# A four-direction scan: the order of three PSUM fills, and two directions' rows of y kept in DRAM

**Profile.** The page is one execution under the profiler, slowest core; times in us unless marked ns, Lnnn a source line. Parts: engine busy times, 40 slices in busy tenths (PEclk is TensorE's granted clock), DMA queues, the critical chain, the costliest instruction groups (busy, mean ns, idle before and its releaser), DMA issues. The chain is left out here.

```text
span 2829.5 us, 29669 instructions
## 1 busy us (share of the span) xinstructions
PE 2447.8 (87%) x8914; PEld 1280.0 (45%) x8914; DVE 2217.8 (78%) x5825; ACT 1787.3 (63%) x1674; POOL 1513.1 (53%) x955
## 2 busy tenths in 40 slices
PE   6699989899999999999999898999986886579996
PEld 4244444444444444444444444444443443269982
DVE  7388898888888888889888888889898479463336
ACT  2567677777777767777767777777764463513336
POOL 0257777667666666666666666776665266100001
PEclk9589999999999989999999999999998898779996
DMA  1000000000000000000000000000000110101110
GB/s 50 3 0 9 14 12 17 1 26 9 1 1 1 1 1 1 0 9 9 6 16 1 12 9 9 9 9 9 1 1 1 52 25 0 33 1 35 35 40 29
DMA packets 14469, 35.19 MB, mean 12 GB/s; under 512 B 3222, under 2 KB 9934, under 8 KB 13643
## 3 DMA queue, kind: packets, MB, share of 16 engines
q1 hardware_dynamic: 13682, 31.76, 4.0%
q0 software_dynamic: 464, 1.48, 0.2%
q10 hardware_dynamic: 168, 0.06, 0.0%
HBM read 27.82 MB, written 5.48 MB: 12 GB/s over the span
## 5 line engine op out<-in xcount | busy, mean ns | idle before, releaser
L455 PE MATMUL n_ps_sum<-n_hr,s_tri 128*128 128x384 f32 (+1 forms) x2432 | 1094.2, 548 | 140.8 <-DVE n_hr L711 140.8
L711 DVE SCALAR_TENSOR_TENSOR n_hr<-n_ps_sum,n_bcs,n_phi 128x192 f32<-128x192 f32 x2432 | 890.1, 405 | 260.1 <-PE n_ps_sum L455 254.5
L700 DVE SCALAR_TENSOR_TENSOR n_hr<-n_wgt,n_bcs,n_ps_m 127x192 f32<-127x192 f32 x2432 | 881.2, 401 | 0.1
L455 PEld LDWEIGHTS n_ps_sum<-n_hr,s_tri 128*128 128x128 f32 (+1 forms) x2432 | 393.3, 195 | 637.7 <-issue 428.0
L521 ACT ACTIVATE n_wgt<-n_ps_s,s_eps 127x1024 f32<-127x1024 f32 x456 | 491.6, 1112 | 191.6 <-PE n_ps_s L395 189.8
L595 POOL TENSOR_TENSOR n_quarter<-n_quarter,n_hr 127x768 f32<-127x768 f32 x152 | 275.5, 1812 | 589.5 <-DVE n_hr L711 586.9
L395 PE MATMUL n_ps_s<-s_adiag,n_cum 32*127 32x512 f32 x1824 | 492.3, 692 | 46.5 <-ACT n_phi L512 21.2
L505 ACT ACTIVATE n_phi<-n_ps_s 127x2048 f32<-127x2048 f32 x152 | 285.4, 1877 | 203.7 <-PE n_ps_s L395 202.4
L596 POOL TENSOR_TENSOR n_quarter<-n_quarter,n_hr 127x768 f32<-127x768 f32 x152 | 318.9, 2098 | 11.9
L592 POOL TENSOR_TENSOR n_quarter<-n_hr 127x768 f32<-127x768 f32 x152 | 275.9, 1815 | 64.9 <-DVE n_hr L711 56.3
L395 PEld LDWEIGHTS n_ps_s<-s_adiag,n_cum 32*127 32x127 f32 x1824 | 134.7, 195 | 310.3 <-issue 129.5
(11 more groups left out here) (220 smaller groups left out, 3097.9 us busy)
## 6 DMA issues: line engine op xcount, KB each, us to landing
s_tw<-in_tw SPq DMA_DIRECT2D x8, 648.0 KB, 4.9
n_xs<-n_xb SPq DMA_DIRECT2D x6, 576.0 KB, 2.8
p_ti<-in_ti SPq DMA_DIRECT2D x8, 432.0 KB, 4.0
n_xb<-n_xs SPq DMA_DIRECT2D x6, 571.5 KB, 4.1
s_low<-n_xs SPq DMA_DIRECT2D x4, 571.5 KB, 4.1
f_x<-in_x SPq DMA_DIRECT2D x2, 864.0 KB, 8.6
g_x<-in_x SPq DMA_DIRECT2D x2, 864.0 KB, 7.9
c_x<-in_x SPq DMA_DIRECT2D x2, 864.0 KB, 7.4
```

The source lines that it names most:

```text
L455: nc.tensor.matmul(ps_sum[:, g % 2, 0:2 * E], s.tri[0:rows, k % 2, :], hr[0:rows, b, n0:n0 + 2, :].rearrange("p n e -> p (n e)"), start=Tr ...
L700: ins = v_.scalar_tensor_tensor(hr[0:CH, b, n, :], wgt[0:CH, q % 2, n, :], bcs[0:CH, q % 3, n:n + 1], ps_m[0:CH, q % 2, 0:E], ALU.mult, AL ...
L711: ins = v_.scalar_tensor_tensor(hr[:, b, n, :], ps_sum[:, g % 2, i * E:(i + 1) * E], bcs[:, q % 3, N + n:N + n + 1], phi[:, q % 3, n, :], ...
```

**Timings so far.**

| | before |
|---|---|
| median of 3 runs | 2837.73 us |
| profiled execution, its time | 2831.31 us |
| its span | 2829.5 us |
| TensorE matmul, busy | 2447.8 us (87%) |
| VectorE, busy | 2217.8 us (78%) |
| ScalarE, busy | 1787.3 us (63%) |
| GpSimd, busy | 1513.1 us (53%) |
| mean of 16 DMA engines | 12 GB/s |
| granted clock of TensorE, 240 to 2170 us | 0.95 to 0.97 |

**Task.**

```python
xs = jnp.stack([xf, xf[..., ::-1], xt, xt[..., ::-1]], axis=1)
dbc = jnp.einsum('bkcl,krc->bkrl', xs, x_proj_w)
dlt, b, c = (dbc[:, :, :R], dbc[:, :, R:R + N], dbc[:, :, R + N:])
dlt = jnp.einsum('bkrl,kdr->bkdl', dlt, dt_proj_w) + dt_proj_b[None, :, :, None]
dlt = jax.nn.softplus(dlt)
dA = dlt[..., None] * A_log[None, :, :, None, :]
phi = jnp.exp(-jnp.cumsum(dA, axis=3))
dbx = dlt[..., None] * jnp.swapaxes(b, 2, 3)[:, :, None] * xs[..., None]
h = phi * jnp.cumsum(dbx / (phi + 1e-12), axis=3)
y = jnp.einsum('bkdln,bknl->bkdl', h, c) + Ds[None, :, :, None]
y1 = y[:, 0]
y2 = y[:, 1, :, ::-1]
y3 = jnp.swapaxes(y[:, 2].reshape(Bs, E, Ws, Hs), 2, 3).reshape(Bs, E, L)
y4 = jnp.swapaxes(y[:, 3, :, ::-1].reshape(Bs, E, Ws, Hs), 2, 3).reshape(Bs, E, L)
ys = (y1 + y2 + y3 + y4).reshape(Bs, E, Hs, Ws)
```

**Modification.** The rows of y of directions 0 and 2 are no longer turned back and added. SyncE writes each to DRAM and reads it back for the step of direction 1 or 3 at the same positions and image, where GpSimd adds it to that step's sums; only the rows of directions 1 and 3 are turned back and added. The third decay fill is issued one place earlier, ahead of the turn of dtx; a preparing fill comes after it and not before it, alone in its slot, and ScalarE takes it after the Sigmoid of the third part. Ahead of parts 0 and 1 TensorE waits once until all fills are taken, where it waited for one bank pair at a time. The copies to DRAM of the permuted input are issued in the same walk over the slots.

```diff
-        late = n > 0 and blocks[n - 1][2] == 2
-        for T, piece in ((f - 10 + late, ("rows", n)), (f - 9 + late, ("dt", n, 0)), (f - 8, ("dt", n, 1))):
-            prep_in.setdefault(T, []).append(piece)
+        prep_in[f - 9], prep_in[f - 8], prep_in[f - 7] = ("rows", n), ("dt", n, 0), ("dt", n, 1)
...
-        order = prep_in.get(T, []) + [(T + 1, 2)] * valid(T + 1)
+        order = [(T + 1, 2)] * valid(T + 1) + [prep_in[U] for U in (T,) if U in prep_in]
...
@@ sync
+                if valid(T - 1) and not joins(T - 1):
+                    k, c, b, _ = steps[T - 1]
+                    sp.wait_ge(y_row, T)
+                    sp.dma_start(ys[k // 2, c, b], ysl[0:CH, (T - 1) % 2, :]).then_inc(y_saved[(T - 1) % 2], 16)
+                if valid(T + 1) and joins(T + 1):
+                    k, c, b, _ = steps[T + 1]
+                    before = partner(T + 1)
+                    sp.wait_ge(y_saved[before % 2], 16 * like(before))
+                    sp.wait_ge(y_row, T)
+                    sp.dma_start(yin[0:CH, (T + 1) % 2, :], ys[k // 2, c, b]).then_inc(y_loaded[(T + 1) % 2], 16)
@@ tensor
+            def wait_both():
+                if fills >= 1:
+                    pe.wait_ge(taken, fills)
...
-                if q >= 3:
-                    pe.wait_ge(y_added, q - 2)
+                if q >= 3 and joins(q - 3):
+                    pe.wait_ge(y_added, joined(q - 3))
...
-                    if i == 0 and valid(T - 2):
+                    if i == 0 and valid(T - 2) and joins(T - 2):
                         turn_back(T - 2)
                     if i == 2 and valid(T + 1):
+                        decay_sums(T + 1, 2)
+                    if i == 3 and valid(T + 1):
                         turn_dtx(T + 1)
-                    if i == 3:
-                        for piece in prep_in.get(T, []):
...
-                    if i == 3 + (T in prep_in) and valid(T + 1):
-                        decay_sums(T + 1, 2)
+                    if i == 4 and T in prep_in:
...
                     if i == 6 and valid(T + 2):
+                        wait_both()
                         for j in first_two[T + 2]:
                             decay_sums(T + 2, j)
@@ scalar
-                for piece in prep_in.get(T, []):
...
                 if valid(q):
                     gate_of(q, 2).then_inc(gated, 1)
-                    decay_of_last(q).then_inc(taken, 1)
+                if T in prep_in:
...
+                if valid(q):
+                    decay_of_last(q).then_inc(taken, 1 + (T in prep_in))
...
@@ gpsimd, rest_of(q)
-                if q >= 2:
-                    pool.wait_ge(y_back, q - 1)
+                if joins(q):
+                    pool.wait_ge(y_loaded[q % 2], 16 * like(q))
+                    link(pool, pool_step, p_.tensor_tensor(x[:, 1], x[:, 1], yin[0:CH, q % 2, :], ALU.add))
+                if q >= 2 and joins(q - 2):
+                    pool.wait_ge(y_back, joined(q - 2))
+                elif q >= 2:
+                    pool.wait_ge(y_saved[q % 2], 16 * like(q - 2))
@@ vector, add_y(q)
-                dve.wait_ge(y_back, q + 1)
+                dve.wait_ge(y_back, joined(q))
...
-                    if k == 0:
+                    if k == 1:
                         ins = v_.tensor_scalar(out, row, dsum, None, ALU.add)
-                    elif k == 2:
+                    else:
                         ins = v_.tensor_copy(out, row)
-                    else:
-                        ins = v_.tensor_tensor(out, out, row, ALU.add)
...
-                    if i == 1 and valid(T - 2):
+                    if i == 1 and valid(T - 2) and joins(T - 2):
                         add_y(T - 2)
```

More of the change, by code:

```diff
@@ L272, in scan @@
     Q, NB = len(steps), len(blocks)
-    slots = range(-10, Q + 2)
+    slots = range(-9, Q + 2)
     valid = lambda q: 0 <= q < Q
@@ L276, in scan @@
     last_step = lambda n: blocks[n + 1][3] - 1 if n + 1 < NB else Q - 1
+    joined = lambda q: sum(st[0] % 2 for st in steps[:q + 1])
+    like = lambda q: sum(st[0] % 2 == steps[q][0] % 2 for st in steps[q % 2:q + 1:2])
+    joins = lambda q: steps[q][0] % 2 == 1
+    kept_at = {(st[0], st[1], st[2]): q for q, st in enumerate(steps)}
+    partner = lambda q: kept_at[steps[q][0] - 1, steps[q][1], steps[q][2]]
     first_in_chain = lambda q: q < B or steps[q - B][0] != steps[q][0]
@@ L298, in scan @@
     last_fill = lambda q: fill_of[q, 2] + 1
+    PERMUTE = list(range(9, 25, 3))
     with ExitStack() as ctx:
@@ L317, in scan @@
         ysl = sb("n_ysl", [128, 2, E])
+        yin = sb("n_yin", [128, 2, E])
+        ys = nc.dram_tensor("n_ys", (K // 2, NCH, B, CH, E), F32).ap()
         xs = nc.dram_tensor("n_xs", (EM, TILES, LP), F32).ap()
@@ L333, in scan @@
         dtx_ready = sem("n_dtx_ready")
+        y_saved, y_loaded = ([sem(f"n_{name}{i}") for i in range(2)] for name in ("y_saved", "y_loaded"))
         weights_in = [sem("n_weights_in0"), sem("n_weights_in1")]
@@ L353, in _ @@
             sp.dma_start(xs[:, :, L:LP], s.xi[:, :, L:LP]).then_inc(staged, 16)
[L354 to L365, removed]
+            for T in slots:
+                if T in PERMUTE:
+                    i = PERMUTE.index(T)
+                    sp.wait_ge(permuted, i + 1)
+                    t, lo = i // 2, (i % 2) * L // 2
+                    sp.dma_start(xs[:, t, lo:lo + L // 2], stage).then_inc(staged, 16)
+                if valid(T) and steps[T][0] < 2 and (T + 1 == Q or steps[T + 1][0] != steps[T][0]):
+                    k = steps[T][0] + 2
+                    sp.wait_ge(filled, last_fill(T))
+                    sp.wait_ge(turned, T + 1)
+                    for own, name in ((s.adiag, "adiag"), (s.x_bc, "x_bc"), (s.x_dt, "x_dt"), (s.wdt, "wdt")):
+                        sp.dma_start(own[:, k % 2, :, :], d[name][:, k]).then_inc(weights_in[k % 2], 16)
+                for n in range(NB // 2, NB):
+                    if (n - 3 >= NB // 2 and T == last_step(n - 3)) or (n - 3 < NB // 2 and T == PERMUTE[-1] + 1):
                         _, c0, size, _ = blocks[n]
@@ L474, in _ @@
                         running_sum(q, p)
-                    if i == 0 and valid(T - 2):
+                    if i == 0 and valid(T - 2) and joins(T - 2):
                         turn_back(T - 2)
                     if i == 2 and valid(T + 1):
+                        decay_sums(T + 1, 2)
+                    if i == 3 and valid(T + 1):
                         turn_dtx(T + 1)
-                    if i == 3:
-                        for piece in prep_in.get(T, []):
-                            if piece[0] == "rows":
-                                step_rows(piece[1])
-                            else:
-                                steps_of(*piece[1:])
-                    if i == 3 + (T in prep_in) and valid(T + 1):
-                        decay_sums(T + 1, 2)
+                    if i == 4 and T in prep_in:
+                        if prep_in[T][0] == "rows":
+                            step_rows(prep_in[T][1])
+                        else:
+                            steps_of(*prep_in[T][1:])
                     if i == 5 and valid(T + 1):
@@ L526, in copy_rows @@
             def copy_rows(n):
[L528 to L532, removed]
+                w, at = CH * blocks[n][2], banks_of(fill_of["rows", n])
+                nc.scalar.activation(dlt[:, 0:w], ps_s[0:B * R, at, 0:w], ACT.Copy).then_inc(dlt_ready, 1)
             def steps_of(n, g):
@@ L542, in steps_of @@
                 nc.scalar.activation(t_exp[:, tiles, 0:w], ps_s[:, at:at + m, 0:w], ACT.Abs, bias=bias).then_inc(soft, 1)
-                nc.scalar.activation(t_lin[:, tiles, 0:w], ps_s[:, at:at + m, 0:w], ACT.Relu, bias=bias).then_inc(taken, 1)
+                nc.scalar.activation(t_lin[:, tiles, 0:w], ps_s[:, at:at + m, 0:w], ACT.Relu, bias=bias).then_inc(soft, 1)
             def exp_of(n):
                 w = CH * blocks[n][2]
-                act.wait_ge(soft, 2 * (n + 1))
+                act.wait_ge(soft, 4 * (n + 1))
                 nc.scalar.activation(t_exp[:, :, 0:w], t_exp[:, :, 0:w], ACT.Exp, scale=-1.0).then_inc(exp_ready, 1)
@@ L567, in _ @@
                         gate_of(q, j).then_inc(taken, 1)
-                for piece in prep_in.get(T, []):
[L569 to L572, removed]
                 if valid(q):
                     gate_of(q, 2).then_inc(gated, 1)
-                    decay_of_last(q).then_inc(taken, 1)
-                if T + 8 in first_of:
-                    exp_of(first_of[T + 8])
+                if T in prep_in:
+                    if prep_in[T][0] == "rows":
+                        copy_rows(prep_in[T][1])
+                    else:
+                        steps_of(*prep_in[T][1:])
+                if valid(q):
+                    decay_of_last(q).then_inc(taken, 1 + (T in prep_in))
+                elif T in prep_in:
+                    if prep_in[T][0] == "rows":
+                        act.wait_ge(dlt_ready, prep_in[T][1] + 1)
```

(13 more changed lines are left out.)

**Effect.** New time over old: 1.0455, so slower.

The changed kernel took 2959.42 us (median of 4 runs, 2956.21 to 2966.3) against 2835.15 us before in the same comparison: 1.0455 times as long, 95% interval 1.0389 to 1.052. The prediction was 2772 us, faster. Its profiled execution took 2966.3 us, span 2964.5 us.

What follows compares the result with a forecast made beforehand. VectorE was taken to set the pace in the scan, so its removed work shortens it one for one; 33 us from its additions plus 33 us from the reordering, about 66 off 2838, gave 2772 us, range 2730 to 2815.

Steps and rivals of the forecast that it cites:

- VectorE's additions: VectorE in the scan: about 40 us of additions removed in directions 0 and 2, 5 to 9 us back, net 33 us.
- the 20.2 us: Recorded time of VectorE's additions of y in one of directions 0 and 2, counted as removed beside 19.4 us.
- twice 76: Direction 1 on VectorE: scalar form at 336 ns replaces an addition near 275 ns, 76 times two instructions, 5 to 9 us back.
- the gain of the reordering: Slots with a preparing fill: third part filled ahead ends ScalarE's 1.43 us delay, joint wait costs nothing; about 33 us saved.
- the forecast gain of 0.4 us each: Estimated part of ScalarE's 1.43 us delay kept as gain in each slot with a preparing fill.
- The forecast's 84: Count of slots with a preparing fill, some 84, each taken to gain 0.4 us, about 33 us.
- the place of the preparing work: Slots with a preparing fill: third part filled ahead, ScalarE should be done before TensorE wants the banks; no cost entered.
- The named rival: Joint wait holds back first bank pair 1.46 us in 84 slots, 123 us; ends near 2928 us; chance 0.05 slower by over 0.5%.

**Why the prediction was wrong.**

**The main cause.** The change made the kernel slower because the third decay fill, moved one place earlier in TensorE's fixed order, reaches its wait before ScalarE has taken the first bank pair, and holds everything behind it. It shows in the slots in which ScalarE also computes a logarithm. In one of them TensorE stood 1.42 us at the fill, on top of gaps of 0.65 and 0.84 us; before, it stood 0.92 us there. In the second slot of a block of six steps the mean granted clock fell from 0.97 to 0.80, and the slot grew from 12.90 to 15.93 us. Together the 27 slots with a logarithm grew by 93.4 us in the profiled executions, of 132.5 in the whole scan. With this one fill issued one place later again the changed kernel took 2867.7 instead of 2959.4 us, 1.0123 instead of 1.0455 times the kernel before, about 93 us; the net loss was 129 us (4.55% of 2835). By itself, in a kernel without the rest of the reordering and only in slots without a preparing fill, the early fill cost 1.1%, about 30 us. So the 93 us hold for the changed kernel, in which the fill is early in every slot; alone it costs less.

**The second cause.** The preparing fill (the sums from which a later block's step sizes are made) was moved behind the third part and, for blocks of three chunks, one slot later. ScalarE then takes it between the third Sigmoid and the last Exp, and this Exp frees both bank pairs; in one such slot TensorE stood 2.10 us and VectorE 2.73 us. With the third fill one place later and without the joint wait (TensorE's one wait for all four banks), the kernel still took 1.0067 times the time of before, where keeping y in DRAM alone took 0.9877: about 54 us. Whether the later slot or the order inside it costs more was not tried.

**Right: VectorE's additions.** The prediction took 33 us for two directions' additions of y that VectorE no longer makes, with the DRAM transfers and GpSimd's addition off the path. Alone this part took 2795.7 against 2830.5 us, 35 us less, and VectorE was busy 33.5 us less. The working was looser than its result: the 20.2 us cover only 64 of the 76 instructions of direction 0 (24.1 us in the whole span), and direction 1 has 76 such instructions and not twice 76. By the whole rows it would have been about 39 us. With the reordering in place it was worth 1.0649 / 1.0455, about 53 us; why more, no run here separates.

**Wrong: the gain of the reordering.** The step that failed is "with the third part filled ahead, ScalarE should be done before TensorE wants the banks, and the joint wait should then cost nothing", valued at 33 us saved. The reordering alone measured 186 us lost. It was reasoned from one slot without a logarithm, in which ScalarE had already taken the first pair when the third fill came up. Even in such slots the forecast gain of 0.4 us each did not show. With the preparing fill behind the third part, but the third fill behind the turn of dtx and no joint wait, places 3 and 4 of a block of six steps (counted from 0) took 15.78 and 12.75 us, where the kernel with only y kept in DRAM took 15.79 and 12.74; place 5, which mostly had no such fill before, and place 0 behind it took 1.56 and 1.33 us more. (The forecast's 84 is the number of these fills; in the kernel before they stood in 76 slots.) In the changed kernel TensorE's weight loads for decay fills waited 144.9 us for the last Exp, where they had waited 89.2. What was left out above all is that the wait of the third fill itself moves too. It needs the first Sigmoid, and in the slot with the logarithm that Sigmoid starts some 2.4 us later (a table load of 1.28 and a Ln of 1.16 us ahead of it). In the kernel before, the fill already stood 0.92 us for it in such a slot: there the old place had no room to give.

**Wrong: the place of the preparing work was read as harmless.** The prediction looked only at the time at which the third part is filled, not at what ScalarE does between the third Sigmoid and the last Exp after the change. In one slot of the kernel without the early third fill and without the joint wait, ScalarE ran Abs and Relu (0.9 us each) between the two, and both bank pairs came free only behind the Exp.

**The named rival was wrong too, though its time was near.** It put 2928 us on the joint wait, which would hold back the first bank pair. Without the joint wait the changed kernel took 1.0493 times the time of before, no less than with it; with the third fill one place later, taking the joint wait out as well gained 16 us by the ratios and 3.4 us in the profiled scans, where the rival had put 123. Its 2928 us lay 31 us from the measured time by luck.

**What to carry to other kernels.**

Moving an instruction earlier in an engine's fixed order moves its wait earlier as well: before doing so, look in the trace for the slot in which its releaser is latest (here the one with an extra table load and a logarithm), not the typical one, and count what then stands behind it. Put short extra work of an engine where its result is not the release of a shared buffer, and let each buffer be released by its own instruction. Where engines wait for each other in every slot and TensorE has little slack, price a new gap by the slots that lose the clock and not by the gap alone: here the same early fill cost 0.66 us in a slot that kept the clock and 2.9 us in the mean of those that lost it.

**What the runs showed of the hardware that was not expected.**

The clock multiplied the cost of the stall. In the kernel with y kept in DRAM and only the third fill early, the two second slots of a block with a logarithm whose granted clock stayed at 1.00 took 13.31 us for 12.65 without the early fill, 0.66 us more. The 15 whose clock fell below 0.9 took 16.02 us for 13.10, 2.9 us more. In one slot that lost the clock TensorE had been idle for 0.74, 0.84 and 1.27 us before the fill, and the next pair of running sums took 1.65 us for 0.91. In one that kept it the gaps were 0.77, 0.84 and 1.23 us and the pair took 0.91. So the gaps inside the slot do not decide it by themselves; what else does, no run here separates. The Trainium skill, "TensorE: Matmul & The Clock Gate", section "What's actually happening", describes two levels, half rate when TensorE has been idle and full rate when busy. The trace agrees in that the same pair of matmuls took 1.65 or 0.91 us, 1.8 times as long in the slow stretch. That slot had no single long pause, only several short ones.

In the slot with the logarithm the table load took 1.28 us and the next activation began within 0.01 us of its end (768.02 plus 1.28, then the Ln at 769.31). The Trainium skill, "ScalarE: Activation LUTs", section "What ACT_TABLE_LOAD costs", has 1283 ns for the load, the same as the mean in the profile of the kernel before, but adds about 1380 ns of drain to each switch; the timelines here show no such second part, and the measurement decides.
